# Decoder block: single PSUM banks for the transposed scores, a fourth bank for the maxima, and the first chunk's head inside the attention stage

**Trace summary.** One profiled execution on the slowest core, in us unless ns is written; L12 is line 12 of the kernel. 1 busy time (PEld: TensorE's weight loads), 2 busy tenths in 40 slices (PEclk: granted clock), 3 DMA queues, 4 the chain that ended last, 5 costly groups with the idle time before them and its releaser, 6 DMA issues.

```text
span 1213.6 us, 18448 instructions
## 1 busy us (share of the span) xinstructions
PE 1148.9 (95%) x6476; PEld 584.9 (48%) x6476; DVE 1048.5 (86%) x1974; ACT 832.4 (69%) x1386; POOL 293.3 (24%) x403
## 2 busy tenths in 40 slices
PE   6999999999999999999999999997899999999995
PEld 4544333333333333333333333333467778767775
DVE  5688799999999999999999999985799899898875
ACT  4321577777787777777777777774778777778852
POOL 2124010110110111011011000013565456545421
PEclk9999899999999999999999999999999999999998
DMA  5877112650330431332133100024111121000001
GB/s 171 251 217 243 53 36 34 142 112 16 62 59 6 63 58 24 45 58 41 29 61 55 18 11 6 6 69 109 55 35 39 52 70 48 24 18 18 1 18 36
DMA packets 45916, 74.95 MB, mean 62 GB/s; under 512 B 10112, under 2 KB 23808, under 8 KB 45824
## 3 DMA queue, kind: packets, MB, share of 16 engines
q0 software_dynamic: 9648, 27.27, 13.2%
q1 hardware_dynamic: 36176, 46.50, 12.8%
HBM read 47.53 MB, written 25.69 MB: 60 GB/s over the span
## 4 chain that ended last, share of the span: by engine, by line
PE 75%; DVE 16%; ACT 3%; issue 3%; POOL 1%; DMA 1%; SPq 1%; DVEq 0%; ACTq 0%; POOLq 0%
PE ps L1242 21%; PE ps L1361 20%; PE ps L1205 15%; DVE maxes L849 10%; PE ps L1520 4%; PE ps L1440 4%; PE ps L1347 3%; PE ps L1505 2%; PE ps L1449 2%; ACT prob L619 1%; ACT pe_ L688 1%; PE ps L1459 1%; DVE xhat L1100 1%; DVE maxes L842 1%; PE ps L1409 1%
## 5 line engine op out<-in xcount | busy, mean ns | idle before, releaser
L849 DVE TENSOR_REDUCE maxes<-ps 128x1 f32<-128x512 f32 x968 | 608.6, 683 | 55.1 <-PE ps L1242 55.1
L619 ACT ACTIVATE prob<-ps 128x1024 f32<-128x1024 f32 x512 | 495.7, 1021 | 149.1 <-PE ps L1347 146.1
L1242 PE MATMUL ps<-Ks,Qs 48*128 48x512 f32 x1024 | 363.5, 475 | 17.8 <-DVE maxes L842 2.6
L1242 PEld LDWEIGHTS ps<-Ks,Qs 48*128 48x128 f32 x1024 | 143.1, 184 | 359.7 <-DVE maxes L849 323.5
L1361 PE MATMUL ps<-prob,V_all 128*32 128x512 f32 x2048 | 273.6, 606 | 0.7 <-ACT prob L619 0.7
L1347 PE MATMUL ps<-Qs,Ks 50*128 50x512 f32 x1024 | 238.1, 411 | 3.3 <-DVE parts L874 2.1
L330 POOL DMA_DIRECT2D Qs<-qk_scratch x90 | 44.4, 500 | 486.1 <-PE ps L1361 486.0
L1347 PEld LDWEIGHTS ps<-Qs,Ks 50*128 50x128 f32 x1024 | 133.9, 186 | 19.5 <-ACT prob L619 11.6
L688 ACT ACTIVATE pe_<-ps,nmx 128x64 f32<-128x64 f32 x512 | 109.4, 376 | 7.2 <-DVE nmx L1019 7.1
L539 POOL TENSOR_TENSOR pe_<-pe_,rsum 128x512 f32<-128x512 f32 x64 | 66.6, 1050 | 55.6 <-DVE rsum L1036 55.6
L1520 PE MATMUL ps<-t_p,fT 128*128 128x256 f32 x512 | 77.8, 295 | 0.0
(11 more groups left out here) (115 smaller groups left out, 1232.1 us busy)
## 6 DMA issues: line engine op xcount, KB each, us to landing
qk_scratch<-parts SPq DMA_DIRECT2D x32, 512.0 KB, 5.3
Qs<-qk_scratch POOLq DMA_DIRECT2D x90, 128.0 KB, 5.3
Ks<-qk_scratch POOLq DMA_DIRECT2D x90, 128.0 KB, 7.8
o_scratch<-ot SPq DMA_DIRECT2D x128, 32.0 KB
on_raw<-o_scratch SPq DMA_DIRECT2D x8, 512.0 KB
r_raw<-r_scratch SPq DMA_DIRECT2D x16, 256.0 KB
x_in<-in_x SPq DMA_DIRECT2D x8, 512.0 KB, 4.0
out<-xo SPq DMA_DIRECT2D x8, 512.0 KB, 2.8
```

The lines of the kernel that those rows point to most:

```text
L619: act.activation(prob[:, par, h].rearrange("p a q -> p (a q)"), ps[:, 2 * h:2 * h + 2, :].rearrange("p a q -> p (a q)"), ACT.Exp).then_inc ...
L849: dve.tensor_reduce(maxes[:, qc, j * BLK + blk, half:half + 1], ps[:, MAX_BANK["tile", t], :], AX.X, ALU.max).then_inc(max_reduced, 1)
L1242: pe.matmul(ps[:, bank, :], stack(Qs[g], j, STACK, slice(q0, q0 + P)), stack(Ks[g], j, STACK, slice(half * 512, (half + 1) * 512)), start= ...
```

**Starting point.**

| what | value |
|---|---|
| median of 3 runs | 1218.48 us (1216.84 to 1220.51) |
| the profiled execution's own time | 1215.71 us |
| its span | 1213.6 us |
| granted TensorE clock, mean | 0.993 |
| PE busy | 1148.9 us (95%) |
| DVE busy | 1048.5 us (86%) |
| ACT busy | 832.4 us (69%) |
| reductions of the maxima tiles (L849) | 608.6 us, 968 of 683 ns |
| exponentials of the transposed scores (L619) | 495.7 us, 512 of 1021 ns |
| VectorE waiting for the maxima matmuls (L1242) before L849 | 55.1 us |

**Computes.**

```python
# B, S, E = 4, 1024, 256; H = 16 heads of D = 16; context of 64 rows; hidden size F = 1024; float32
def decoder(x, ctx):
    x = x + self_attention(layernorm(x))          # qkv, softmax(q k^T) / sqrt(E), values, output projection
    x = x + cross_attention(layernorm(x), ctx)    # softmax(q k^T / sqrt(D)) over 64 context rows, projection
    x = x + ffn(layernorm(x))                     # ternary W_fc, gelu, layernorm with weight and bias, ternary W_proj
    return x

energy = einsum('bqhe,bkhe->bqhk', q, k)          # self-attention, not scaled before the softmax
attn = softmax(energy, axis=-1) / sqrt(E)
out = einsum('bihv,bvhd->bihd', attn, v)
```

**Patch.** The transposed scores go one tile at a time through a ring of three banks (0 to 2), with one exponential of 512 columns per tile. The third tile of the next unit stands ahead of the value product and the fourth behind it. The maxima get bank 3 as a fourth. The ot copy stands between the third and the fourth exponential. The first chunk's output projection goes behind the value products of units 250 and 251, its transposes behind those of unit 254, in banks 6 and 7; its residual, statistics and normalisation go into VectorE's preparation work. The last preparation step (`prepare(4)`, bank 5) moves from inside the phase before the first chunk to its end. Some buffers are declared in another order.

```diff
+TAIL = {(kind, 0, i): 6 + i for kind in ("out", "t2") for i in range(2)}
+TAIL_OUT = LAST_ROWS + 7          # LAST_ROWS is 243
+TAIL_T2 = GROUPS * UNITS - 2
+EXPS = GROUPS * UNITS * 4
+ST_HEADS = (1, 0, 3, 2)
+ST_BANKS = 3
+MAX_BANKS = (3, 5, 6, 7)
-MAX_BANK = {use: 5 + n % 3 for n, use in enumerate(MAX_RING)}
+MAX_BANK = {use: MAX_BANKS[n % 4] for n, use in enumerate(MAX_RING)}
-MAX_BEFORE = {use: MAX_RING[n - 3] for n, use in enumerate(MAX_RING) if n >= 3}
+MAX_BEFORE = {use: MAX_RING[n - 4] for n, use in enumerate(MAX_RING) if n >= 4}
...
-            def exps(U, par):
-                for h in range(2):
-                    act.wait_ge(st_done, 2 * U + h + 1)
-                    act.activation(prob[:, par, h].rearrange("p a q -> p (a q)"),
-                                   ps[:, 2 * h:2 * h + 2, :].rearrange("p a q -> p (a q)"),
-                                   ACT.Exp).then_inc(exp_done, 1)
+            def exps(U, lo, hi):
+                for n in range(4 * U + lo, 4 * U + hi):
+                    j = ST_HEADS[n % 4]
+                    act.wait_ge(st_done, n + 1)
+                    act.activation(prob[:, U % 2, j // 2, j % 2, :], ps[:, n % ST_BANKS, :], ACT.Exp).then_inc(exp_done, 1)
...
                 if U + 1 < GROUPS * UNITS:
                     act.wait_ge(pv_done, U)
-                    exps(U + 1, (U + 1) % 2)
+                    exps(U + 1, 0, 3)
+                if U == TAIL_T2:
+                    t2_copy(0, 0)
+                    t2_copy(0, 1)
                 if U % KB == KB - 1:
                     act.wait_ge(pv_done, U + 1)
                     act.wait_ge(o_written, O_WRITES * (U // KB))
                     act.activation(ot[:], ps[:, 4, :], ACT.Copy).then_inc(o_copied, 1)
+                if U + 1 < GROUPS * UNITS:
+                    exps(U + 1, 3, 4)
...
# VectorE, preparation
             dve.wait_ge(f_weights, F_LOADS)
+            for k in range(2):
+                x1_half(0, k)
+            x1_stats(0)
...
+                if i == 0:
+                    x1_apply(0)
...
# TensorE
-            def scores(U, h):
+            def scores(U, k):
...
-                if U:
-                    pe.wait_ge(exp_done, 2 * U + h - 1)
-                for j in ((1, 0), (2, 3))[h]:
-                    i = pe.matmul(ps[:, j, :], ...)
-                i.then_inc(st_done, 1)
+                if n >= ST_BANKS:
+                    pe.wait_ge(exp_done, n - ST_BANKS + 1)
+                pe.matmul(ps[:, n % ST_BANKS, :], ...).then_inc(st_done, 1)
...
                 max_tile(t)
                 scores(U + 1, 0)
                 max_tile(t + 1)
                 scores(U + 1, 1)
                 max_tile(t + 2)
+                scores(U + 1, 2)
                 values(U)
                 if LAST_ROWS < U <= LAST_ROWS + 4:
                     prepare(U - LAST_ROWS - 1)
+                if TAIL_OUT <= U < TAIL_OUT + 2:
+                    out_proj(0, U - TAIL_OUT)
+                if U == TAIL_T2:
+                    t2(0)
+                scores(U + 1, 3)
                 max_tile(t + 3)
 
-            pe.wait_ge(o_copied, HALVES)
-            pe.wait_ge(max_reduced, TILES)
-            pe.wait_ge(m_copied, HALVES)
+            pe.wait_ge(exp_done, EXPS)
...
-                out_proj(c + 1, 0)
-                out_proj(c + 1, 1)
-                if c == -1:
-                    prepare(4)
+                if c >= 0:
+                    out_proj(c + 1, 0)
+                    out_proj(c + 1, 1)
...
                 x_scores(c + 1, 1)
+                if c == -1:
+                    prepare(4)
```

More of the change, by code:

```diff
@@ L67 @@
 PHASES = range(-2, NCH + 2)
-RING = [(kind, c + off, i) for c in PHASES for kind, i, off in RING_PHASE if 0 <= c + off < NCH]
+TAIL = {(kind, 0, i): 6 + i for kind in ("out", "t2") for i in range(2)}
+RING = [(kind, c + off, i) for c in PHASES for kind, i, off in RING_PHASE if 0 <= c + off < NCH and (kind, c + off, i) not in TAIL]
 BANK = {tile: n % 4 for n, tile in enumerate(RING)}
+BANK.update(TAIL)
 BEFORE = {tile: RING[n - 4] for n, tile in enumerate(RING) if n >= 4}
@@ L199, in build @@
         xhat = sb("xhat", [P, BLK, F])
-        xn2T = sb("xn2T", [P, KT, CH])
+        x1_b = sb("x1_b", [P, BLK, E])
         on_raw = sb("on_raw", [P, KT, CH])
@@ L205, in build @@
         x_b = sb("x_b", [P, BLK, E])
-        x1 = sb("x1", [P, BLK, E])
-        x1_b = sb("x1_b", [P, BLK, E])
         x2 = sb("x2", [P, BLK, E])
         x2_f = sb("x2_f", [P, 2, BLK, E])
+        q2T = sb("q2T", [P, KT, CH])
+        xn_2 = sb("xn_2", [P, BLK, E])
+        x1 = sb("x1", [P, BLK, E])
         xn_1 = sb("xn_1", [P, BLK, E])
-        xn_2 = sb("xn_2", [P, BLK, E])
+        xn2T = sb("xn2T", [P, KT, CH])
         xn3T = sb("xn3T", [P, 2, KT, CH])
-        q2T = sb("q2T", [P, KT, CH])
         nmx = sb("nmx", [P, 2 * BLK, 8])
@@ L633, in abs_part, with t2_copy @@
                                accum_out=abs_sum[:, h, i // 2:i // 2 + 1]).then_inc(abs_summed, 1)
+            def t2_copy(c, k):
+                if not 0 <= c < NCH:
+                    return
+                act.wait_ge(t2_done, 2 * c + k + 1)
+                if c:
+                    act.wait_ge(q2_done, 2 * c)
+                act.activation(xn2T[:, k, :], ps[:, BANK["t2", c, k], :], ACT.Copy).then_inc(t2_copied, 1)
             xT_copy(0, 0)
@@ L646, in _ @@
                 part1(c, 3)
-            exps(0, 0)
+            exps(0, 0, 4)
             for U in range(GROUPS * UNITS):
@@ L771, in _ @@
                 pt_copy(c, 6)
-                t2_copy(c + 1, 0)
-                t2_copy(c + 1, 1)
+                if c >= 0:
+                    t2_copy(c + 1, 0)
+                    t2_copy(c + 1, 1)
                 pt_copy(c, 7)
@@ L917, in _, with x1_half, x1_stats, x1_apply @@
             reciprocals(0, 0, B - 1)
+            def x1_half(c, k):
+                if not 0 <= c < NCH:
+                    return
+                dve.wait_ge(out_done, 2 * c + k + 1)
+                dve.wait_ge(xb_ready, c + 1)
+                if c:
+                    dve.wait_ge(x1b_ready, c)
+                dve.tensor_tensor(x1[:, 2 * k:2 * k + 2, :], ps[:, BANK["out", c, k], :].rearrange("p (b e) -> p b e", b=2),
+                                  x_b[:, 2 * k:2 * k + 2, :], ALU.add).then_inc(x1_added, 1)
+            def x1_stats(c):
+                if not 0 <= c < NCH:
+                    return
+                dve.wait_ge(x1_added, 2 * c + 2)
+                for blk in range(BLK):
+                    i = dve.bn_stats(stats[:, 0, blk, :], x1[:, blk, :])
+                i.then_inc(stats2_done, 1)
+                dve.wait_ge(stats2_done, c + 1)
+                dve.tensor_copy(touch[:], stats[:, 0, 0, 0:1])
+                for blk in range(BLK):
+                    i = dve.bn_aggr(mv[:, 0, blk, :], stats[:, 0, blk, :])
+                i.then_inc(mv2_ready, 1)
+            def x1_apply(c):
+                if not 0 <= c < NCH:
+                    return
+                dve.wait_ge(rstd2_ready, c + 1)
+                if c:
+                    dve.wait_ge(t2_done, 2 * c)
+                for blk in range(BLK):
+                    i = dve.tensor_scalar(xn_1[:, blk, :], x1[:, blk, :], mv[:, 0, blk, 0:1], rstd[:, 0, blk:blk + 1],
+                                          ALU.subtract, ALU.mult)
+                i.then_inc(xn2_ready, 1)
             dve.wait_ge(c_weights, C_LOADS)
@@ L975, in add_b_f @@
                 dve.wait_ge(prep_mm, 5)
[L976 to L1010, removed]
+                dve.tensor_copy(b_f[:], ps[:, 5, 0:E]).then_inc(prep_done, 1)
             def score_max(c, i):
@@ L1145, in _ @@
                 x_recip(c, 4)
-                for k in range(2):
-                    x1_half(c + 1, k)
-                x1_stats(c + 1)
+                if c >= 0:
+                    for k in range(2):
+                        x1_half(c + 1, k)
+                    x1_stats(c + 1)
                 ft_low(c - 2, 6)
@@ L1157, in _ @@
                 x_recip(c, 6)
-                x1_apply(c + 1)
+                if c >= 0:
+                    x1_apply(c + 1)
                 x_sums(c, 7)
@@ L1301, in prepare @@
                     for t in range(HT):
-                        i = mm(ps[:, 6, 0:E], lb[:, t, :], t_p[:, t, :], t, HT)
+                        i = mm(ps[:, 5, 0:E], lb[:, t, :], t_p[:, t, :], t, HT)
                 else:
@@ L1341, in scores @@
                 g, (qc, kb) = group % NG, divmod(s, KB)
-                if kb == 0 and h == 0:
+                n, j = 4 * U + k, ST_HEADS[k]
+                if kb == 0 and k == 0:
                     pe.wait_ge(m_loaded, 16 * HG * (U // KB + 1))
-                if U:
-                    pe.wait_ge(exp_done, 2 * U + h - 1)
-                for j in ((1, 0), (2, 3))[h]:
-                    i = pe.matmul(ps[:, j, :], stack(Ks[g], j, ROWS, slice(kb * P, (kb + 1) * P)),
```

(37 more changed lines are left out.)

**Outcome.** The kernel now needs 0.71% less time.

The kernel after takes 1211.57 us (median of 6 runs, 1207.01 to 1214.0) against 1218.88 us; the ratio is 0.9929, 95% interval 0.9904 to 0.9954. The profiled execution has a span of 1208.6 us, 5.0 less than before, and a mean granted clock of 0.986 instead of 0.993. The runs of the changed kernel differ in that clock from 0.979 to 0.989, and on the whole the lower it is, the longer they take; how many of them are hit moves the median by some microseconds.

The account below looks back on a forecast made before the run. The prediction took two near-equal limits, the score-bank loop (2.5 us a unit) and VectorE's reductions (2.48 us), to bound the attention stage. Its terms, -36 + 12 - 12 + 1 = -35 us, gave 1183 us, range 1169 to 1198.

Parts of the forecast that it names:

- the main part: Attention units with maxima tiles: eight units take 20.65 us, 1.2 less, over 30.4 such stretches: -36 us.
- the tail: Last 13 or so units, without maxima tiles: 1.9 to 2.0 us a unit becomes 2.5, plus moved work: about +12 us.
- the serial head: From the end of the last value product (826.0) to the first chunk's q2 (837.86): this stretch goes, -11.8 us.
- a preparation step put off: Last preparation step, now behind the first scores: delays the first chunk by perhaps 1 us.
- the fourth maxima bank frees VectorE: Attention units: VectorE no longer idles 0.22 us for the next maxima tile; eight units could take 20.1 us.
- the loop: Three single score banks: value product, last score, exponential, next unit's third score and hand-overs take 2.5 us a unit.
- the fourth score: A unit's last score tile, behind the value product: taken as 0.4 us of the 2.5 us cycle.
- some slack: Units with maxima tiles: two near-equal limits won't mesh perfectly, so 20.65 us was taken for eight units.
- VectorE as the next limit: Maxima reductions: four take 2.48 us, so eight units with about 0.3 for small operations take 20.1 us.
- the way to slower: TensorE's queue: score cycle and wait for a reduced tile add up, 2.8 us a unit, about 1240 us; slower 0.04.

Follow-up runs that it names:

- the banks alone: Changed kernel with the first chunk's output projection and transposes back behind the attention stage, single score banks and four maxima banks kept: 1214.4 us, 0.9922 against the kernel before.
- the head alone: Kernel before with only the first chunk's output projection and transposes moved into the last attention units, score pairs and three maxima banks kept: 1219.3 us, ratio 1.002.

**Why the prediction was wrong: the way was right, the size was not.**

I forecast 1183 us, from -36 us in the main part, +12 us in the tail, -12 us for the serial head and +1 us for a preparation step put off. Measured are 1211.57 us. In the profiled executions the span is 5.0 us shorter: -20.8 us in the main part (29 halves of eight units), +20.4 in the tail (the last 16 units), -5.4 behind the last ot copy and +0.7 ahead of the first. Of the 30 us between this and the forecast, the main part has 15.2, the tail 8.4 and the head 6.6.

**The main cause.** The changed kernel is held by a loop through its three single score banks: fourth score, its exponential, the next unit's third score, value product, 2.61 us a unit. In the main part that replaces a loop of 2.70 us a unit through the three maxima banks: maxima tiles 0.48, a reduction 0.69, the third maxima tile 0.53, the value product 1.00. So the change wins 0.76 us in eight units and 20.8 us in all. In the last units, which have no maxima tiles, it replaces score pairs that ran at 1.9 to 2.0 us a unit and loses. With the moved head and the clock on top, the tail grew from 38.7 to 59.1 us, nearly as much as was won. The loop was shown directly: with the exponential of the fourth tile cut from 512 to 128 columns, which leaves out part of the computation, and every matmul kept, the step behind it fell from 0.65 to 0.33 us, the units that VectorE doesn't hold from 2.61 to 2.27 us, and the kernel to 1160.83 us. The tail's part was shown by a kernel with four score banks and the fourth score ahead of the value product only there: units of 1.95 to 2.19 us, the tail 50.1 us, 1202.06 us in all.

**Right: the fourth maxima bank frees VectorE.** Its idle time ahead of the reductions that TensorE's maxima tiles ended fell from 55.1 to 19.0 us. With three maxima banks and all else as changed, eight units take 22.16 us instead of 21.09 and the kernel 1236.51 us.

**Right in kind, too small: the loop.** I named the loop and gave it 2.5 us a unit and 20.65 us for eight. The step that failed is the fourth score, taken as 0.4 us from a score row of 0.39. In the loop it follows the value product and 0.53 us pass until its exponential starts, in units with and without maxima tiles; why it takes that long is not shown. The other steps came close to the forecast (0.65 with its hand-over, 0.43, 1.00). The forecast had added some slack to the loop, so eight units are 0.44 us over it: 12.8 us in 29 halves. With that, and with 29 halves counted rather than 30.4 (1.7 us), -36 becomes about -22. Another 1.5 us went where ScalarE sums the weights' absolute values: one half of 22.56 us instead of 21.09, where the kernel before had slack enough (21.84).

**Right in kind, wrong in size: VectorE as the next limit.** I took four reductions as 2.48 us and so 20.1 us for eight units. But 2.48 us is from the start of the first to the end of the last, and reductions overlap. With the shortened exponential VectorE is the limit, and nine reductions in a row take 5.47 us, so four are worth 2.4 us, and eight units take 19.72 us. The loop was not "just above" VectorE's pace: 2.61 us stood against 2.4, and by VectorE alone eight units would have been 1.4 us shorter.

**Right in kind, too small: the tail.** +12 us were forecast. With the banks alone and the clock at its upper level the tail is 8.9 us longer. The other 11.5 us come with the moved head: two halves of the output projection of about 1.9 us each, the transposes (1.1 us) with a wait of 0.8 us for the normalised rows, and 5.6 us of the lower clock, which the forecast had at nothing.

**Missed: the granted clock.** From 796 to 811 us it was 0.54, mostly the level of 1.2 instead of 2.4 GHz. What came before was a stretch in which TensorE was busy 9.64 of 11 us. The chain of waits prices it by its own rows: value products of 1.85 to 1.86 instead of 0.99 us (three), scores of 0.77 and 0.79 instead of 0.47 and 0.50 (two units), half a projection of 3.71 instead of 1.92 us, about 5.6 us together. Its cause stays open. It differs from run to run: with the banks alone four executions took 1203.0 to 1204.4 us at a mean granted clock of 0.991 or 0.992 and six 1213.3 to 1222.0 us at 0.972 to 0.980, so the median of 1214.4 us hides what those banks are worth at the upper clock. The Trainium skill, TensorE: Matmul & The Clock Gate, Part 1, What's actually happening, says of this clock that "the default state is throttled, and activity releases the throttle". The trace agrees in part. With four score banks in the tail the clock fell to 0.66 between 811 and 818 us, where TensorE was busy 3.89 of 7 us. But in the changed kernel itself TensorE was busy only 12.02 of 15 us from 811 to 826 us, and was granted 1.00 there.

**Wrong: the serial head is saved.** The forecast gave the head 11.8 us, the path from the last value product to the first chunk's q2. That path did vanish: q2 now starts at 826.32 us, right behind the last value product, instead of at 837.86. But the first chunk's probabilities start at 844.19 us instead of 845.75. GpSimd, which makes them, first normalises the second chunk at 839.57 us (838.88 before), and this waits for loads that are issued behind the last ot copy. The failed step is the path: behind q2 it goes through GpSimd, and what the move won there was about GpSimd's own idle time, 2.22, 1.48 and 1.74 us in the kernel before and none after. So 5.4 us are won behind the tail. The preparation step that was put off, forecast at 1 us, takes 3.62 us of TensorE there, but GpSimd, which is waited for, is not later for it. With the head's move alone the kernel takes 1219.3 us (ratio 1.002, 0.9993 to 1.0048): 7.3 us more in the tail and 4.5 fewer behind it.

**Not it: the way to slower.** I had feared that the loop and the wait for a reduced tile add up to 2.8 us a unit. With four maxima banks they did not. With three and single score banks they come near: 22.16 us for eight units, 2.77 each.

**What to carry to other kernels.**

A faster stretch is bought with an order and a number of banks. Ask what the same order costs in the stretches where the old limit wasn't there; here the tail without maxima tiles, with the head moved into it, gave back what the main part won, and a ring of its own for the tail brought 9.5 us. When an accumulating product stands in an in-order queue between two tiles of a small ring, write down the loop "tile, reader, next tile, product" and take each step from its start to the start of the next, from rows where the same neighbours stand around it: a matmul's row of 0.39 us stood here for a step of 0.53. Take an engine's pace from a long row without a gap, not from a short one: four reductions in 2.48 us hid a pace of 2.4. And before moving a serial head forward, look at what the following engine waits for next: here the move won about as much as that engine had idled, 5.4 of 11.8 us.

**What was not expected of the hardware.**

- Reductions of 512 float32 columns out of PSUM last 0.68 us each and follow each other at 0.61 us (nine in 5.47 us). The 2.48 us of four are no rate, as they hold the last one's whole 0.68.
- An exponential of 512 columns takes 604 ns on the mean and one of 1024 takes 1021, but four of 512 in a row take 2.06 us and two of 1024 in a row 1.94. Cutting exponentials in halves costs ScalarE little when it isn't held up. In the whole kernel they are busy 531.9 instead of 495.7 us.
- Taking the fourth score tile out from behind the value product, with three banks, makes the kernel 7% slower (1303.6 us): the product then waits for the exponential that frees the tile's bank. The Trainium skill, PSUM — Partial Sum Buffer, Specifications (TRN2), gives 8 banks of 512 float32 values per partition. That agrees with the use here: one score or maxima tile of 512 fills a bank, and three for scores, four for maxima and one for the values are all there are.
- GpSimd's power of 128x4 took 3.15 us in the tail and 1.03 us in the kernel before. In the three profiles with the head moved (the changed kernel, the head alone, the tail with four score banks) VectorE was at the ternary weights (2.35 us of 2048 columns) at the time, and the other 23 powers of the changed kernel took 1.01 to 1.04 us; whether VectorE is the cause was not tried.
